# Two moves in the order of an attention head: ACT's query copy ahead of the first exponentials, DVE's first reciprocal behind qlo

**Profile.** One profiled execution on the slowest core, in us unless ns is written; L12 is line 12 of the kernel. 1 busy time (PEld: TensorE's weight loads), 2 busy tenths in 40 slices (PEclk: granted clock), 3 DMA queues, 4 the chain that ended last, 5 costly groups with the idle time before them and its releaser, 6 DMA issues.

```text
span 594.9 us, 10188 instructions
## 1 busy us (share of the span) xinstructions
PE 564.7 (95%) x3116; PEld 475.5 (80%) x3116; DVE 452.1 (76%) x897; ACT 316.9 (53%) x694; POOL 312.1 (52%) x307
## 2 busy tenths in 40 slices
PE   6999999999999999986999999999999999888996
PEld 3798788888888888875888888878888888777885
DVE  3877587888778887667788888888888888955544
ACT  3856434334343343355666666766666777563432
POOL 4444365766656755215556666656677777630000
PEclk9997999999999999999899999999999999999998
DMA  7700322121121210000122222111111111110002
GB/s 226 289 2 1 86 101 79 62 88 53 61 85 56 88 53 0 0 10 18 37 81 79 79 79 79 62 33 54 54 53 53 53 46 44 36 37 19 0 1 71
DMA packets 24853, 35.82 MB, mean 60 GB/s; under 512 B 3100, under 2 KB 20060, under 8 KB 24572
## 3 DMA queue, kind: packets, MB, share of 16 engines
q1 hardware_dynamic: 24828, 35.51, 18.3%
HBM read 25.93 MB, written 1.18 MB: 46 GB/s over the span
## 4 chain that ended last, share of the span: by engine, by line
PE 90%; DVE 3%; ACT 3%; issue 2%; DMA 1%; POOL 1%; SPq 0%; DVEq 0%; ACTq 0%
PE bank L276 25%; PE bank L277 25%; PE bank L278 24%; PE bank L1381 5%; PE bank L1355 2%; PE bank L1338 2%; PE bank L1177 1%; PE bank L1311 1%; PE bank L1205 1%; PE bank L1317 1%; ACT kraw L600 1%; PE bank L1183 1%; DMA ctxT<-in_ctxT 1%; PE bank L1231 1%; ACT A L608 0%
## 5 line engine op out<-in xcount | busy, mean ns | idle before, releaser
L717 ACT ACTIVATE Pm<-bank,nbias,qsc 128x256 f32<-128x256 f32 x128 | 72.5, 585 | 59.1 <-DVE nbias L1043 59.1
L529 POOL TENSOR_TENSOR Pm<-Pm,prec 128x512 f32<-128x512 f32 x64 | 66.7, 1042 | 53.3 <-DVE prec L1048 53.3
L655 ACT ACTIVATE hidhi<-hid 128x512 fp32r<-128x512 f32 x48 | 30.3, 632 | 117.4 <-DVE hid L959 98.1
L464 POOL TENSOR_TENSOR wlo<-wraw,whi 128x768 fp32r<-128x768 f32 x24 | 44.1, 1840 | 71.9 <-ACT whi L661 71.9
L955 DVE TENSOR_TENSOR act<-act,CE 128x512 f32<-128x512 f32 x48 | 65.2, 1358 | 18.1 <-ACT act L649 18.1
L276 PE MATMUL bank<-XThi,wlo 128*128 128x512 f32 x192 | 75.0, 390 | 0.0
L278 PE MATMUL bank<-XTlo,whi 128*128 128x512 f32 x192 | 74.7, 389 | 0.0
L277 PE MATMUL bank<-XThi,whi 128*128 128x512 f32 x192 | 74.7, 389 | 0.0
L1039 DVE TENSOR_REDUCE smax<-bank 128x2 f32<-128x512 f32 x64 | 43.7, 682 | 11.4 <-PE bank L278 11.4
L523 POOL TENSOR_TENSOR qsc<-qss,mhalf 128x4 f32<-128x4 f32 x32 | 32.3, 1010 | 36.9 <-DVE qss L1035 36.9
L476 POOL TENSOR_TENSOR ksq<-kraw 128x512 f32 (+1 forms) x32 | 44.2, 1381 | 14.2 <-DVE kss L839 9.5
(11 more groups left out here) (192 smaller groups left out, 1667.9 us busy)
## 6 DMA issues: line engine op xcount, KB each, us to landing
wraw<-in_moe SPq DMA_DIRECT2D x24, 384.0 KB, 3.0
wqraw<-in_wq SPq DMA_DIRECT2D x32, 128.0 KB, 2.1
phhi<-PHhi SPq DMA_DIRECT2D x32, 128.0 KB, 2.0
phlo<-PHlo SPq DMA_DIRECT2D x32, 128.0 KB, 2.1
CE<-combine SPq DMA_DIRECT2D x7, 512.0 KB
wo<-in_wo SPq DMA_DIRECT2D x1, 2048.0 KB, 13.7
wff<-in_wff SPq DMA_DIRECT2D x10, 192.0 KB, 2.6
x<-in_x SPq DMA_DIRECT2D x2, 512.0 KB, 5.9
```

The costliest lines, as they stand in the source:

```text
L464: nc.gpsimd.tensor_tensor(wlo[t][:], wraw[t][:], f32(whi[t][:]), ALU.subtract).then_inc(w_lo, 1)
L529: nc.gpsimd.tensor_tensor(pm, pm, prec[par][:, b, :].unsqueeze(2).broadcast_to([P, 2, SEQ]), ALU.mult).then_inc(s_norm, 1)
L717: act_(Pm[par][:, b, i, :], bank[4 + b][:, tile_cols(i, SEQ)], ACT.Exp, bias=nbias[:, b, i:i + 1], scale=qsc[par][:, 2 * b + i:2 * b + i + ...
```

**Old kernel.**

| what | value |
|---|---|
| time, median of 3 executions | 594.97 us (594.93 to 597.96) |
| profiled execution | 596.7 us, span 594.9 us, mean granted clock 0.988 |
| busy: PE, DVE, ACT, POOL | 95%, 76%, 53%, 52% of the span |
| PE's share of the chain that ended last | 90% (DVE 3%, ACT 3%, issue 2%) |
| POOL L529, multiplication of Pm | 64 times, mean 1042 ns |
| POOL L523, qsc | 32 times, mean 1010 ns |

**Task.**

```python
q = (hidden_states @ Wq).reshape(B, Sq, H, D)          # here D = 128, H = 16
k = (encoder_hidden_states @ Wk).reshape(B, Skv, H, D)
v = (encoder_hidden_states @ Wv).reshape(B, Skv, H, D)
q = rmsnorm(q, gq)
k = rmsnorm(k, gk)
scores = jnp.einsum('bqhd,bkhd->bhqk', q, k) * scale
attn = jax.nn.softmax(scores, axis=-1)
out = jnp.einsum('bhqk,bkhd->bqhd', attn, v)
return out.reshape(B, Sq, H * D) @ Wo
```

**Patch.** In each head ACT copies and squares the next head's queries (query_high) ahead of the first two exponentials of this head instead of behind them. DVE takes the low part of these queries (query_low) ahead of the first reciprocal of this head's sums instead of behind it.

```diff
                 N = n + h * HEADS
                 if at not in (0, 1):
                     out_high(N - 2)
-                softmax_exp(N, par, 0, at in (0, 1))
                 if at != LAST:
                     query_high(N + 1)
+                softmax_exp(N, par, 0, at in (0, 1))
                 if at == 0:
                     head_product_high(7)
                 else:
...
                 if at is None or at + 2 <= LAST:
                     query_weights_high(N + 2, 16 * (N + 3))
-                softmax_recip(N, par, 0)
                 if at != LAST:
                     query_low(N + 1)
+                softmax_recip(N, par, 0)
                 if at == 0:
                     head_product_low(7)
                 else:
```

**Outcome.** The kernel now needs 1.6% more time.

The change makes the kernel slower: 605.98 us (median of 4, 605.48 to 607.22) against 596.47 us (median of 4, 594.93 to 598.4), a ratio of 1.0161 with a 95% interval of 1.0118 to 1.0204. The profiled execution took 606.42 us with a span of 604.6 us, 9.7 us above the span before.

A forecast was written before the change was run, and what follows sets the result against it. A 7.78 us loop per head was taken to give way to a two-head chain through olo, 8.3 + 7.61 = 15.9 us, 7.95 a head. An extra 0.16 us over some 27 heads, 4.3 us, gave 599.2 us, range 594 to 603.

The forecast's parts named there:

- a loop from nbias to nbias: In the attention heads before the change: nbias, exponentials, query work, PTlo, klo, qsc, Pm's multiplication, next nbias; about 7.78 us a head.
- the pair adds about 1.0 us between qhi and olo: In each head, the two exponentials now between qsq and PThi add 1.0 us to 7.17 us from qhi's start to olo's end.
- the transposes start 0.1 us behind olo: In each head, olo ends some 8.2 us after the queries are ready and Pm's transposes start at 8.3.
- The term per head: In the heads, two take 8.3 + 7.61 = 15.9 us, 7.95 each against 7.78; estimated loss 0.16 us a head.
- 0.16 us over some 27 of the 32 heads: The whole predicted loss: 4.3 us more in the attention heads, with nothing changed outside them.
- DVE's reciprocal behind qlo costs nothing: On DVE in each head: the reciprocal would wait for the later exponentials anyway, and PTlo waits for PThi longer still.
- The prediction's way to a faster kernel: First nbias no longer waits out POOL's 1.04 us on Pm: two heads about 15.0 us, kernel about 587; chance of faster 0.17.

**Why the prediction was wrong in size.**

The direction held: slower was forecast at 599.2 us, and the kernel went from 596.47 to 605.98 us. The size did not: 9.5 us instead of about 4, outside the range that ended at 603.

The names: qhi and qsq are ACT's copy and square of the next head's queries, PThi and PTlo the high and low part of the transposed probabilities, klo the low part of the keys; olo is the low part of an earlier head's context, and PE's transposes of the probabilities (Pm) need the bank that olo is read from.

The main cause of the measured outcome: the change puts ACT's first pair of exponentials (1.1 us) between the query copies and PThi. PTlo, klo, the query sums, qsc, nbias and olo all follow, and PE's transposes of Pm wait for olo. PTlo starts 2.70 us after qhi instead of 1.72; the earlier qhi gives back 0.49 us of that (0.03 instead of 0.52 us behind the queries). So olo ends 8.20 us after the queries (360.98 to 369.18) instead of 7.69 (364.61 to 372.30), and since this chain reaches the transposes of the following head, a head pays half of it, 0.25 us: 8.03 us instead of 7.78. That the place on ACT is what matters was shown by one more exponential of 0.55 us: ahead of PThi a head took 8.55 us, behind khi 8.02. In 19 plain heads this makes 4.8 of the 9.7 us between the two traces; the other 4.9 lie mostly at the entry and where the second half of the tokens begins.

Step by step:

- The step that a loop from nbias to nbias sets the pace before was right. With an exponential of 0.55 us added in that loop, a head of the kernel before took 8.32 us instead of 7.78.
- The step that the pair adds about 1.0 us between qhi and olo was right: 7.17 us from qhi's start to olo's end became 8.17 (361.01 to 369.18).
- The step that the transposes start 0.1 us behind olo was too small. In the head that it was read from it was 0.10 us (372.30 to 372.40), but one head earlier 0.23 (364.53 to 364.76); after the change it is 0.23 (369.18 to 369.41). That makes the sum of two heads 16.04 instead of 15.9 us and a head 8.02 instead of 7.95. The term per head was forecast at 0.16 us (7.95 less 7.78 is 0.17) and is 0.25: in the 19 plain heads 4.8 us instead of 3.0.
- The step that missed most: 0.16 us over some 27 of the 32 heads was taken as the whole loss, with nothing for the heads at the entry and at the half. The start of the second transposes, which is the entry into the heads, came 2.5 us later (297.19 instead of 294.72). Before, the exponentials' table was loaded while ACT waited for nbias (at 274.93); in the new order the load stands behind qsq (at 280.07), and khi and the next scores wait for it and for the exponentials. With the first head alone in the old order, 1.7 us came back. But not all of this is the order's: 0.9 us of it was there ahead of the first moved instruction, behind a stretch in which the granted clock was 0.83 (270 to 280 us), where it was 1.00 in the trace before. In a kernel with the new order, one more exponential behind khi and the full clock there, khi came 1.2 us late instead of 2.1, counted from the first query copy.
- The four heads from the fifteenth transposes to the nineteenth lost 2.0 us together. Read in the two traces, not tried: the queries are late there in any case, behind XTlo, and the old order used that wait for the exponentials (398.14 us, qhi at 399.24). In the new one they follow the late queries (qhi at 404.13, exponentials at 405.10), and PE waits 0.35 us for PTlo. Here qhi is only 0.15 us earlier against the transposes (0.20 instead of 0.35), so hardly anything is given back, and the first of these heads loses 0.83 us.
- The step that DVE's reciprocal behind qlo costs nothing was right in the company of ACT's move, where it even saves: with ACT's move alone the kernel took 610.64 us and a head 8.17. It isn't right by itself: DVE's move alone made the kernel 1.1% slower (604.26 us), because POOL's row of Pm, kn and wqlo then starts 1.3 us later and pushes qsc.
- The prediction's way to a faster kernel was that nbias passes ahead of POOL's work on Pm. It did not happen. nbias took 0.91 us in the head shown and ended with POOL's multiplication (367.67 + 0.91 = 368.58; 367.52 + 1.04 = 368.56), where the same instruction for the second pair takes 0.16. This way was also priced too high, at 0.9 us of the sum of two heads: before the change that nbias took 0.67 us instead of 0.16, so the rows gave 0.5. The Trainium skill's page "SBUF — State Buffer", section "Who interferes with whom", says that a DVE instruction with two inputs in SBUF contends with a GpSimd instruction that reads SBUF, and the later one blocks until the first is done; the trace agrees, at 0.75 us in the head shown.
- One chain was overlooked: queries, exponentials, PThi, PTlo, weighted context, scores, queries, within one head. It takes about 8.00 us after the change (an estimate: the 8.55 us of the kernel with one more exponential, less its 0.55), just under the chain to olo. It explains why another 0.55 us ahead of PThi cost 0.52 us a head and not half of it.

**What to carry to other kernels.**

When an instruction is moved ahead of another on an in-order engine, what it passes is not gone: it now stands in front of all that followed. Here qhi gained 0.49 us and everything behind PThi lost 0.98. Time the consumer that ends last (olo), not the instruction that was moved, and look for every chain that closes through the moved place, within one iteration and over two. Then walk through the first iteration and the irregular ones by themselves: half of this loss, 4.9 of 9.7 us, was outside the plain heads. There the old order had used waits that the new one leaves empty, as far as the two traces show; about 0.9 us of it came from a lower clock and not from the order.

**What the runs showed of the hardware that was not expected.**

- A small reciprocal (128x2, 0.17 us) moved behind one DVE instruction of 0.69 us made the kernel 1.1% slower, since all of POOL's row in a head starts from it.
- Small DVE instructions pay for POOL's large ones: after the change nbias (128x2) took 0.16 us alone and up to 0.92 us beside POOL's multiplication of Pm; qss (128x4) took 0.17 us, and 0.38 us beside wqlo with DVE's move alone.
- A table load of 1.28 us cost nothing where ACT waited anyway. Behind the query copies, with the pair of exponentials behind it, khi came 1.2 us later at the same full clock.
- Three kernels with one more tile in SBUF had an expert stage 4.9 us longer (195.7 instead of 190.8 us), with not one instruction of it changed: its matmuls on XThi and XTlo took 396 to 397 ns instead of 389 to 390. The cause stays open.
